# The state-space layer of a small language-model tower: its long scale in two halves with carried states, its scans per channel half, and its silu in groups

## The reference, cut to the stage that changes

The tower embeds 16 sequences of 1,024 tokens, and runs attention, an expert layer, this state-space mixer and a second expert layer. The mixer runs at three scales (1,024, 512 and 256 steps), and their results are interpolated to full length, fused and normalised.

## Time and profile before

| what | value |
|---|---|
| time, median of 3 | 11,778.21 us (11,774.79 to 11,778.72) |
| profiled execution: its time, its span | 11,776.12 us, 11,774.4 us |
| busy over the span | PE 76%, DVE 49%, ACT 45%, POOL 39% |
| scans, L1944 | 448, 2,091.9 us busy, 4,669 ns each |
| multiplications, L1938 | 448, 1,021.2 us busy, 1,410.5 us idle before them |
| one sequence: same multiplication from 7,040.60 to 7,358.07 | 317.5 us |
| ScalarE table loads in that sequence | 6, 1.28 us each |
| ScalarE on 128x1024 in SBUF (L1814) | 1.06 us |

### The profile page before, as it was taken

One profiled execution on the slowest core, in us unless ns is written; L12 is line 12 of the kernel. 1 busy time (PEld: TensorE's weight loads), 2 busy tenths in 40 slices (PEclk: granted clock), 3 DMA queues, 4 the chain that ended last, 5 costly groups with the idle time before them and its releaser, 6 DMA issues. The chain is left out here.

```text
span 11774.4 us, 135744 instructions
## 1 busy us (share of the span) xinstructions
PE 8920.8 (76%) x45089; PEld 5492.8 (47%) x45281; DVE 5827.3 (49%) x7616; ACT 5261.8 (45%) x9120; POOL 4621.9 (39%) x2514
## 2 busy tenths in 40 slices
PE   5578888888999913666666766667666659999999
PEld 4422222222476602444444444444444446666666
DVE  2266666666222133666666666666666662222222
ACT  1124444444311202566665656565656653333333
POOL 7601111001132064667766667776666740000000
PEclk6579999999767956888888888888888889999999
DMA  2222111212001221000000000000000000000000
GB/s 86 60 31 34 30 26 31 34 31 33 16 14 30 69 70 36 1 4 5 4 4 5 4 5 4 5 4 5 3 3 4 4 14 15 7 9 9 7 9 7
DMA packets 211219, 227.08 MB, mean 19 GB/s; under 512 B 29193, under 2 KB 163505, under 8 KB 210248
## 3 DMA queue, kind: packets, MB, share of 16 engines
q1 hardware_dynamic: 182008, 169.50, 6.8%
q0 software_dynamic: 28672, 50.72, 1.5%
HBM read 139.32 MB, written 88.87 MB: 19 GB/s over the span
## 5 line engine op out<-in xcount | busy, mean ns | idle before, releaser
L1944 DVE TENSOR_TENSOR_SCAN m_hb<-m_da,m_hb 128x2048 f32<-128x2048 f32 x448 | 2091.9, 4669 | 15.4
L1938 DVE TENSOR_TENSOR m_hb<-m_work,m_dtx 128x2048 f32<-128x2048 f32 x448 | 1021.2, 2279 | 1410.5 <-PE m_stage L2049 1257.6
L2049 PE MATMUL m_stage<-g_ident,m_hb 128*128 128x128 f32 x7168 | 1209.5, 305 | 624.0 <-ACT m_t_relu L1788 468.8
L1824 ACT ACTIVATE m_weighed<-m_stage,m_ct 128x256 f32<-128x256 f32 x3584 | 1416.9, 481 | 581.6 <-PE m_stage L2049 579.5
L593 ACT ACTIVATE a_pt<-a_score 128x1024 f32<-128x1024 f32 x1024 | 1036.6, 1023 | 1331.9 <-PE a_score L770 1328.9
L656 DVE TENSOR_REDUCE a_tops<-a_work 128x1 f32<-128x512 f32 x2048 | 1280.5, 684 | 434.5 <-PE a_work L743 419.9
L2065 PE MATMUL m_y<-g_ident,m_weighed 128*128 128x128 f32 x7168 | 1201.3, 299 | 366.7 <-ACT m_weighed L1824 356.4
L2049 PEld LDWEIGHTS m_stage<-g_ident,m_hb 128*128 128x128 f32 x7168 | 927.6, 157 | 926.2 <-ACT m_t_relu L1788 484.2
L2065 PEld LDWEIGHTS m_y<-g_ident,m_weighed 128*128 128x128 f32 x7168 | 926.9, 155 | 689.0 <-ACT m_weighed L1824 469.9
L1840 ACT ACTIVATE m_da<-m_dt,m_decay 128x1023 f32<-128x1023 f32 (+2 forms) x1536 | 1100.3, 798 | 106.9 <-POOL m_dtx L1673 106.9
L2323 DVE SCALAR_TENSOR_TENSOR t_h<-t_down,t_comb,t_h 128x128 f32<-128x128 f32 x1024 | 288.4, 344 | 1573.4 <-PE t_down L2379 1573.4
(11 more groups left out here) (289 smaller groups left out, 12390.4 us busy)
## 6 DMA issues: line engine op xcount, KB each, us to landing
part_rows<-a_parts SPq DMA_DIRECT2D x32, 768.0 KB, 3.9
a_qs<-part_rows SPq DMA_DIRECT2D x96, 256.0 KB, 9.0
a_ks<-part_rows SPq DMA_DIRECT2D x96, 256.0 KB, 8.8
slots_x<-e_zeros SPq DMA_DIRECT2D x20, 512.0 KB, 4.8
x_rows<-slots_x SPq DMA_DIRECT2D x16, 640.0 KB
slots_y<-x_outs SPq DMA_DIRECT2D x16, 640.0 KB, 4.5
first_layer_out<-g_h SPq DMA_DIRECT2D x16, 512.0 KB, 3.3
m_hl<-first_layer_out SPq DMA_DIRECT2D x16, 512.0 KB, 4.0
```

The costliest lines, as they stand in the source:

```text
L1824: ins = nc.scalar.activation(weighed[:, i, cut], stage[bank][:, cut], ACT.Copy, scale=ct[s][:, t // P, q:q + 1])
L1938: nc.vector.tensor_tensor(hb[:, r].rearrange("p d (n t) -> p d n t", n=NS[s]), work[:].rearrange("p (n t) -> p n t", n=NS[s]).unsqueeze(1) ...
L1944: nc.vector.tensor_tensor_scan(every, da[:, r].rearrange("p d c -> p (d c)"), every, 0.0, ALU.mult, ALU.add).then_inc(s_scan, 1)
L2049: ins = nc.tensor.transpose(stage[bank][:, to:to + P], hb[:, u % 2, d, at:at + P], g.ident[:])
```

The core of the diff, waits and index changes cut:

```diff
+        SEGS = [(s, t, min(HALF, LEN[s])) for s in range(SCALES) for t in range(0, LEN[s], HALF)]
...
             if prev:
-                at[1] += items("out", 2)
+                at[1] += items("out", 3)
                 at[4] += items("fuse")
-            at[2] += items("xi", 1) + items("xi", 2) + items("z", 1) + items("z", 2)
-            at[6] += items("xp", 1)
-            at[8] += items("ct", 1) + items("dt", 1)
-            at[10] += items("xp", 2)
-            at[11] += items("ct", 2) + items("dt", 2)
-            at[12] += items("z")
+            at[2] += items("xi", 1, (0,))
+            at[3] += items("xi", 1, (1,))
+            at[5] += items("xi", 2)
+            at[6] += items("z")
+            at[7] += items("xp", 1)
+            at[8] += items("ct", 1) + items("z", 1, (0,))
+            at[9] += items("dt", 1)
+            at[10] += items("out", 0)
+            at[11] += items("xp", 2) + items("z", 1, (1,)) + items("z", 2)
+            at[12] += items("ct", 2)
+            at[13] += items("dt", 2)
             if nxt:
-                at[13] += items("turn")
-                at[14] += items("xi")
-                at[15] += items("xp")
-                at[16] += items("ct")
-                at[17] += items("dt", 0, (0, 1))
-                at[21] += items("dt", 0, (2, 3))
-            at[18] += items("out")
-            at[26] += items("out", 1)
+                at[12] += items("turn")
+                for j in range(PIECES[0]):
+                    at[13 + j] += items("xi", 0, (j,))
+                at[17] += items("xp")
+                at[18] += items("ct")
+                at[19] += items("dt", 0, (0, 1))
+                at[23] += items("dt", 0, (2, 3))
+            at[18] += items("out", 1)
+            at[26] += items("out", 2)
...
+            def silu(n, which):
+                act.wait_ge(s_taken, n)
+                for buf in which:
+                    rows = buf[:].rearrange("p d t -> p (d t)")
+                    nc.scalar.activation(rows, rows, ACT.Silu).then_inc(s_silu, 1)
+                nc.scalar.preload_act_table_set("natural_log_exp_and_others")
...
+                    if u == SILU_A:
+                        silu(n, [xc[1], xc[2], sz[0]])
+                    if u == SILU_B:
+                        silu(n, [sz[1], sz[2]] + ([xc[0]] if nxt else []))
...
+            def keep_states(b, u):
+                r = u % 2
+                wd = SEGS[0][2]
+                dve.wait_ge(s_scan, (b * NU + (u + 1)) * DT2)
+                nc.vector.tensor_copy(carry[:, :, u * NS[0]:(u + 1) * NS[0]], hb[:, r, :, wd - 1::wd]).then_inc(s_carry, 1)
...
-                    shape = [P, DT2, NS[s], LEN[s]]
-                    nc.vector.tensor_tensor(hb[:, r].rearrange("p d (n t) -> p d n t", n=NS[s]),
-                                            work[:].rearrange("p (n t) -> p n t", n=NS[s]).unsqueeze(1).to_broadcast(shape),
-                                            dtx[s][:].unsqueeze(2).to_broadcast(shape), ALU.mult).then_inc(s_u, 1)
-                    dve.wait_ge(s_u, i + 1)
-                    dve.wait_ge(s_da, i + 1)
-                    every = hb[:, r].rearrange("p d c -> p (d c)")
-                    nc.vector.tensor_tensor_scan(every, da[:, r].rearrange("p d c -> p (d c)"), every, 0.0,
-                                                 ALU.mult, ALU.add).then_inc(s_scan, 1)
+                    for d in range(DT2):
...
+                        shape = [P, NS[g], wd]
+                        nc.vector.tensor_tensor(hb[:, r, d, :].rearrange("p (n t) -> p n t", n=NS[g]),
+                                                work[:].rearrange("p (n t) -> p n t", n=NS[g]),
+                                                dtx[s][:, d, t:t + wd].unsqueeze(1).to_broadcast(shape),
+                                                ALU.mult).then_inc(s_u, 1)
+                        if d == 0:
+                            if 1 <= u <= CARRIED:
+                                keep_states(b, u - 1)
...
+                            dve.wait_ge(s_da, i + 1)
+                        dve.wait_ge(s_u, i * DT2 + (d + 1))
+                        if t:
+                            for m in range(NS[g]):
+                                q = v * NS[g] + m
+                                cut = slice(m * wd, (m + 1) * wd)
+                                ins = nc.vector.tensor_tensor_scan(hb[:, r, d, cut], da[:, r, d, cut], hb[:, r, d, cut],
+                                                                   carry[:, d, q:q + 1], ALU.mult, ALU.add)
+                        else:
+                            ins = nc.vector.tensor_tensor_scan(hb[:, r, d, :], da[:, r, d, :], hb[:, r, d, :], 0.0, ALU.mult, ALU.add)
+                        ins.then_inc(s_scan, 1)
...
                     if u + 1 < NU:
-                        pe.wait_ge(s_u, b * NU + (u + 1))
+                        pe.wait_ge(s_u, (b * NU + (u + 1)) * DT2)
                         spread(b, u + 1)
```

More of the change, by code:

```diff
@@ L1410, in mamba_phase @@
         LEN = [SEQ >> s for s in range(SCALES)]
-        NS = [UW // t for t in LEN]
+        SEGS = [(s, t, min(HALF, LEN[s])) for s in range(SCALES) for t in range(0, LEN[s], HALF)]
+        NSEG = len(SEGS)
+        NS = [UW // t for _, _, t in SEGS]
         UNITS = [ST // n for n in NS]
-        FIRST_UNIT = [sum(UNITS[:s]) for s in range(SCALES)]
+        FIRST_UNIT = [sum(UNITS[:g]) for g in range(NSEG)]
+        LAST_SEG = [max(g for g in range(NSEG) if SEGS[g][0] == s) for s in range(SCALES)]
+        CARRIED = UNITS[0]
         NU = sum(UNITS)
@@ L1431, in mamba_phase @@
         xts = [sb(f"xts{s}", [P, TAPS - 1 + LEN[s]]) for s in range(SCALES)]
-        xc = [[sb(f"xc{s}_{k}", [P, DT2, LEN[s]]) for k in range(2 if s == 0 else 1)] * (1 if s == 0 else 2)
-              for s in range(SCALES)]
+        xc = [sb(f"xc{s}", [P, DT2, LEN[s]]) for s in range(SCALES)]
         sz = [sb(f"sz{s}", [P, DT2, LEN[s]]) for s in range(SCALES)]
@@ L1436, in mamba_phase @@
         dtx = [sb(f"dtx{s}", [P, DT2, LEN[s]]) for s in range(SCALES)]
-        yg = sb("yg", [P, DT2 * SEQ])
+        yg = sb("yg", [P, 2, DT2 * HALF])
+        carry = sb("carry", [P, DT2, ST])
         bc_f = sb("bc_f", [P, SEQ])
@@ L1482, in mamba_phase @@
         s_splits = sem("bc_split_steps")
+        s_silu = sem("silu_done")
+        s_carry = sem("states_carried")
         s_sp = sem("softplus_parts")
@@ L1503, in items @@
             if js is None:
-                js = range({"turn": 2, "fuse": 2, "ct": 1, "xp": -(-LEN[s] // HALF),
-                            "out": -(-LEN[s] // HALF)}.get(kind, PIECES[s]))
+                js = range({"turn": 2, "fuse": 2, "ct": 1, "out": 1}.get(kind) or (-(-LEN[s] // HALF) if kind == "xp" else PIECES[s]))
             return [(kind, s, j) for j in js]
-        START = (items("turn") + items("xi") + items("xp") + items("ct") + items("dt"))
+        START = items("turn") + items("xi") + items("xp") + items("ct") + items("dt")
         def plan(prev, nxt):
@@ L1549, in mamba_phase, with seg_of @@
         END = use_base(LAST) + slot_at(FINAL, NU, True)
[L1550 to L1554, removed]
+        TAIL = items("out", 3) + items("fuse")
+        def seg_of(u):
+            g = max(g for g in range(NSEG) if u >= FIRST_UNIT[g])
+            return g, u - FIRST_UNIT[g]
         def batches(main, eng):
@@ L1584, in mamba_phase @@
         dtx_no = lambda b, s, p: b * 4 + (p + 1 if s == 0 else s + 2)
-        units_done = lambda b, s: b * NU + (FIRST_UNIT[s] + UNITS[s])
+        units_done = lambda b, g: b * NU + (FIRST_UNIT[g] + UNITS[g])
+        scale_done = lambda b, s: units_done(b, LAST_SEG[s])
         @block.sync
@@ L1641, in split @@
                 if not first:
-                    pool.wait_ge(s_b, units_done(b - 1, s))
+                    pool.wait_ge(s_b, scale_done(b - 1, s))
                 go()
@@ L1650, in split, with softplus @@
                 go()
-            def softplus(b, s, p, kr, first):
+            def softplus(b, s, p, first):
                 n = SEQ if s == 0 else DT2 * LEN[s]
@@ L1659, in softplus @@
                 if not first:
-                    pool.wait_ge(s_da, units_done(b - 1, s))
-                    pool.wait_ge(s_u, units_done(b - 1, s))
+                    pool.wait_ge(s_da, scale_done(b - 1, s))
+                    pool.wait_ge(s_u, scale_done(b - 1, s) * DT2)
                 go()
@@ L1725, in main @@
                         row = row_of(use, b)
-                        if use == ("out", 2, 0):
+                        if use == ("out", 3, 0):
                             interpolate(b - 1, 2, not prev)
-                        elif use == ("out", 1, 0):
+                        elif use == ("out", 2, 0):
                             interpolate(b, 1, not prev)
@@ L1734, in main @@
                         elif kind == "dt" and (j % 2 or s == 2):
-                            softplus(row, s, j // 2 if s == 0 else 0, 1 - k if s == 0 else k, s > 0 and not prev)
```

(172 more changed lines are left out.)

41 lines of the change are left out of this document (22 added, 19 removed).

## The result

The changed kernel takes 11,977.0 us (median of 4, 11,965.4 to 11,989.5), the kernel before 11,778.3 us beside it: a ratio of 1.017, 95% interval 1.0152 to 1.0187, about 199 us slower. In the steady part one sequence takes 332.0 us (the same multiplication at 7,011.49 and at 7,343.49 us) where it took 317.5.

The account below looks back on a forecast made before the run. No single engine was taken to be full where the change acts. About 19 us added and 12 removed made 7 us per sequence, 16 times, 112 us slower: 11,890 us, range 11,560 to 12,190.

Parts of the forecast that it names:

- the price of the halves: Undisturbed units on VectorE: halves and extra scans add about 0.5 us for each of some 15 units, 7 us.
- the wait for the second product: Before B can be spread, the product of the second half must be awaited; named without a size.
- the fourth gate and silu: Added per sequence: 5 us for a fourth gate, 7 us on ScalarE for silu in SBUF over 7,168 columns.
- table loads and convolution pieces: Removed per sequence: two of six table loads, 2.6 us, and pile-ups of convolution pieces, estimated 10 us; together 12.
- shorter softplus waits: GpSimd passes two operations per unit, shortening waits of 434.7 us over 26, but stretching units; little is won.
- GpSimd and the scan exclude each other: A 1024-column GpSimd operation takes 2.34 us alone, 6.27 us beside a scan; the half scan behind it waits about 1.1.
- spreading the pieces: Convolution pieces no longer pile up, where ScalarE waited 272.4 us in 13 sequences; estimated 10 us per sequence kept.

## Why the prediction was right in direction and short in size

**The outcome.** Forecast was 11,890 us, slower with a chance of 0.55, in a range of 11,560 to 12,190; measured were 11,977.0 us, 199 us slower than before where 112 had been forecast.

**The main cause is the late spread of B.** The change works on each unit in two channel halves. TensorE spreads B for the next unit into one PSUM buffer and has to wait until VectorE has read it for both halves. With multiply, scan, multiply, scan, the second product ends about 4.7 us into a unit in place of 2.3 us, and TensorE's remaining work of the unit starts that much later. Its wait for the product rose from 118.3 to 629.7 us in about 13 sequences. With a second PSUM buffer, and nothing else changed, the kernel took 11,766.1 us: 211 us less, and 0.16% faster than the kernel before; TensorE then stood idle 0.0 us before the spread. Both products ahead of both scans, with the one buffer, gave 11,822.3 us. The alternating halves alone, put into the kernel before, made that 11,927.3 us, 153 us slower; with products first there it took 11,662.0 us. A second buffer in the kernel before was not tried; there the PSUM tile of the sums still has its full length, and the second buffer used the PSUM that the change frees by cutting that tile to 512 steps.

**The step that failed is the price of the halves.** The prediction named the wait for the second product, but gave it no number; it priced the halves at 0.5 us for each of some 15 undisturbed units, 7 us per sequence, instructions only. Taking the wait away is worth 211 / 16 = 13 us per sequence. The second buffer also removes what the kernel before already waited; the order of products first alone, which leaves 266.4 us of the wait, gave 155 us, 10 per sequence. The missing term could have been estimated from the trace of the kernel before: the product's end moves by a half scan, 2.3 us, and in an undisturbed unit TensorE had come to the spread 1.8 us after the product, so such a unit would gain a wait of some 0.5 us. In the changed kernel 175 waits were counted in about 13 sequences of 28 units, 45 before.

**The direction owes something to luck.** Per sequence the sum had 7 us for the halves, 12 for the fourth gate and silu, 12 taken off for table loads and convolution pieces, and about nothing for shorter softplus waits. Measured in the kernel before, the alternating halves cost 153 / 16 = 10 us: the halves with products first gave back 120 / 16 = 7 us, which the sum did not have, and the alternating order cost 265 / 16 = 17 us. The other parts of the change, which cancelled in the sum, cost 10 us with products first and 3 us in the alternating order. Errors of both signs cancelled in part.

**GpSimd and the scan exclude each other: right in mechanism, and not the cause of the loss.** The prediction said that a half scan would wait about 1.1 us for GpSimd, that units under softplus would grow from 6.65 to 9.1 us, that softplus waits would shrink, and that little would be won. Half scans took 3.15 us beside softplus in place of 2.29, a unit lasted 8.6 us, and ScalarE's softplus waits fell from 434.7 to 136.0 us. The stretched scans look like the culprit, since scan time grew by 459.6 us on the page, but they are not: with the second buffer they were as long (2,629 ns against 2,652), and in the fastest kernel, the kernel before with products first, they were longer (2,909 ns). The forecast that little would be won proved too low where both products came first: there the kernel before gained 120 us. The Trainium skill, SBUF — State Buffer, "Who interferes with whom", says that a VectorE instruction with two SBUF inputs contends with a GpSimd instruction that reads SBUF, and calls this contention an exclusive lock, while a VectorE instruction with at most one SBUF input, outside the 2-port perf modes, does not contend. The trace agrees: GpSimd's operation ended 2.2 us after the scan's end, beside a multiplication that reads B from PSUM and took its usual 1.2 us.

**Shorter scans probably help.** With the multiplication and scan of the whole unit put back, the changed kernel took 11,896.2 us, 74 us more than with products first by halves. TensorE's wait for the product was not longer there (220.3 us against 266.4), but the softplus waits were 240.3 us against 159.5 and the gates waited 617.9 against 466.1. That GpSimd gets in less often beside the longer scan would explain this; no run separates it from the other waits.

**The gain forecast from spreading the pieces did not come.** The prediction took off 12 us per sequence: 2.6 for two table loads less, and an estimated 10 for convolution pieces that stand one to a unit. ScalarE's wait for pieces rose from 272.4 to 343.7 us instead. With products first in both, the changed kernel took 11,822.3 us and the kernel before 11,662.0: segments with their extra scans and fourth gate, the order of pieces, silu in groups and the single `xc` buffer together cost 160 us, 10 us per sequence. Two parts of it are seen. In these two kernels the gates waited 466.1 us and 174.5 us, (466.1 - 174.5) / 13 = 22 us per sequence more, not all of which is lost time; 5 had been forecast for the fourth gate. And leaving out silu and its table loads altogether, in the alternating order, gave 98 us. Neither the order of the pieces nor the single buffer was tried by itself, so how the 160 us divide stays open. In the alternating order the same parts cost 50 us (11,977.0 against 11,927.3), perhaps since TensorE's waits hide some of them; no run tells that.

## What to carry to other kernels

Before an instruction is split and interleaved with the next one, look who waits for its last part: here the consumer of a single PSUM buffer was released a half scan later, and the whole pipeline of another engine moved back. Keep the reads that free a shared buffer first and together, or give the buffer a twin. An instruction that gets longer in the profile need not be the cause: test the wait that it makes for others.

## What was not expected of the hardware

GpSimd also gets in between two scans that follow each other without a break. With products first in the changed kernel, the pair of half scans (start us, us) took 4.47 us when GpSimd was idle and 6.55 us beside softplus:

```profile
7158.22 6.55 DVE L1996 TENSOR_TENSOR_SCAN m_hb<-m_da,m_hb 128x1024 f32<-128x1024 f32 x2
...
7182.53 4.47 DVE L1996 TENSOR_TENSOR_SCAN m_hb<-m_da,m_hb 128x1024 f32<-128x1024 f32 x2
```

```profile
7158.38 4.24 POOL L1689 TENSOR_TENSOR m_dt<-m_t_one,m_t_ln 128x1024 f32<-128x1024 f32 x1 [0.18 <-POOL m_t_one L1688]
```

GpSimd's operation began 0.16 us after the first pair and ended at 7,162.62, 2.15 us before the pair did: room for the second half scan behind it. So cutting a long scan into two, back to back, can let a waiting GpSimd in more often. In the kernel before, two half scans behind two products gave 120 us (11,662.0 against 11,781.9 beside it), with ScalarE's softplus waits down from 434.7 to 360.1 us; how much of the 120 us comes from that is not shown.
